# A four-stage transformer block on eight cores: equal feed-forward halves, masks on VectorE, and constants packed in SBUF's layout

## The chip, the cores and the metric

The kernel runs on all 8 cores of one Trainium2 chip as a program written engine by engine: each engine's instruction stream is given by hand, and semaphores order them. The metric is the device time of one execution in microseconds (us), that of the slowest core. There are no collectives: each pair of cores works on one sequence of the batch of four.

## The reference

x has shape (4, 512, 512), all in float32. The cut reference:

```python
x = x + attn_a(layernorm(x), w_qkv, b_qkv, w_dense, b_dense)   # 32 heads of 16, 8 KV heads, rotary base 1e6, scale 1/16, causal
x = x + ffn(layernorm(x), W_base, b_base, A_w, B_w, router_w, cores)
x = x + attn_b(layernorm(x), Wq, Wk, Wv, Wo)                    # same shapes, rotary base 1e4, scale 1/4, causal
x = x + ffn(layernorm(x), ...)                                  # the same weights again

def ffn(x):                                                     # rank 16, 8 experts
    ax, probs = x @ A_w.T, softmax(x @ router_w.T)
    mixed = einsum('bseq,bse->bsq', einsum('bsr,erq->bseq', ax, cores), probs)
    return x @ W_base.T + b_base + (mixed @ B_w.T) * 2.0
```

With 512 tokens the block-sparse pattern of the first attention is plain causality. Layernorm has no scale or shift.

## The kernel before

**Split of the work.** Two cores share a sequence. Each computes the first attention and the first feed-forward for all 512 tokens, as four tiles n = 0 to 3 of 128 tokens, and the second attention and feed-forward for its own 256 tokens (every second one), as two tiles n = 4, 5. Keys and values of the second attention are made for all four tiles. `own_tile(n)` is true for n = 4, 5; `key_tiles(n)` says how many key tiles a query tile sees.

**Arithmetic.** Every projection runs as three products of float32 numbers that are rounded to a shorter form (hi) plus a remainder (lo): hi·hi, hi·lo and lo·hi (`product`, L800 to L819; L810, L812 and L816 are the three). ScalarE rounds weights and turned activations to hi (L632, L621), and VectorE, or for the later weights GpSimd, subtracts to get lo (L1182, L1176, L566). A unit of 512 columns at 128 rows is 12 matmuls.

**Steps.** The letters of `ORDER` name the steps (`LETTERS`, L142): layer norms in three sets (st1/ap1, st2/ap2, st3/ap3: statistics on VectorE L1029 to L1031, a power on GpSimd L523, the offset on VectorE L1037, the application on ScalarE L615), turned activations (xT, xP, cT, fT), QKV and its drain (L1049, L1052), rotary terms (L1055, L542, L1064), splitting and turning of queries and keys (QT, KT), `nat`, the scores in natural layout that only serve to get each row's maximum, MT, the turned maxima (L879), which SP copies as an extra row into QT (L484), S, the scores with keys in the rows, exponentials on ScalarE (L685), PV (L913), ctx, CT and cT (normalised context), O (output projection with residual), then F24, mix, uT, F and L, the feed-forward.

**Maxima and masks.** For `nat` a block of 32 query tokens of four heads sees `keys_of(n, j)` keys. Where two heads' scores fit one PSUM bank of 512 columns (`two_in_bank`: tiles 0 and 1, and tile 4), one unit holds two heads. TensorE adds the mask to these by a product of `sel_sb` with `neg_sb` or `neg_own_sb` (L872), and VectorE takes both heads' maxima by one reduction (L1110). There are 32 such units in tiles 0 and 1 and 16 in tile 4. Where a unit holds one head, VectorE adds the mask `seen_sb` or `seen_own_sb` and takes the maximum in one custom instruction (L1106), which is followed by a read of its accumulator; there are 96 of those.

**Feed-forward.** `wf` holds 512 columns of the base weight, then 24 (16 of A, 8 of the router). F24 is the product with the last 24, 12 matmuls of 24 columns; VectorE copies them (L1153) and takes the router's maximum (L1156); ScalarE's exponential (L690), VectorE's mixture (L1163, L1168), the turned mixture (uT). F is the product with the 512, and L adds the low-rank part to the same bank as one product of 512 columns in full float32 (L995). VectorE adds the residual from one bank of 512 columns (L1147). GpSimd has added the bias to x before (L529).

**Loads.** SP issues all of them. The weights come in 16 chunks (`CHUNKS`), w1 in four of 384 KB, each chunk as rows of 1,536 bytes for w1, two rows per partition. Tables, masks and the identity are ten separate small tensors and more. The second layer's tables have their own semaphore, `layer2_loaded`. TensorE waits for the identity ahead of the first turn, VectorE for tables and masks ahead of the first QKV drain. Before its first turn and between the first two turns TensorE runs products on zeros (`keep_warm`, L920), ten and eight of them, and later four times two on `sel_sb`.

**Order.** `ORDER` spells each engine's steps letter by letter, and nothing else orders them; the four work banks of PSUM are handed out in the order of TensorE's units.

## Time and profile before

| | |
|---|---|
| time, median of 3 runs | 237.05 us (236.91 to 237.28) |
| the profiled execution's own time | 236.28 us |
| its span on the slowest core (core 1) | 234.5 us |
| spans of the eight cores | 230.9 to 234.5 us |
| busy in the span: PE | 219.9 us (94%) |
| DVE | 158.5 us (68%) |
| ACT | 141.5 us (60%) |
| POOL | 72.5 us (31%) |
| read from HBM | 8.91 MB |
| share of the chain that ended last: PE, DVE, DMA | 77%, 10%, 6% |

The span runs from the first to the last instruction of a core; the time contains also what lies around it. PE is TensorE's matmuls, DVE VectorE, ACT ScalarE, POOL GpSimd, and SPq the queue of SyncE, which issues the DMAs. Matmuls overlap: a matmul's duration is longer than the distance to the start of the next, so costs are read from distances of starts, or from the chain of waits, whose pieces don't overlap. The same holds for VectorE's instructions to a lesser degree.

### The profile page before, as it was taken

Reading aid. Unit: us, or ns where it says so; the run is one execution under the profiler, and the core shown is the slowest. Engines: PE = TensorE matmul, PEld = TensorE weight load, DVE = VectorE, ACT = ScalarE, POOL = GpSimd, SP = SyncE. Lnnn points to the kernel's source line nnn. Section 1 sums busy time; section 2 is a strip of 40 time slices with the busy share of each in tenths; the row PEclk is TensorE's granted clock in tenths of the full one; section 3 lists DMA queues with packets and bytes.
Section 4 is the critical chain, followed back from the end, with each engine's and each line's share of the span. In section 5 each row is a group of like instructions: output and inputs, shape, how many; then the busy total and the mean of one; then the engine's idle time right before and its main releaser. Section 6 shows DMA issues by size and latency. Waiting matters only on the chain.

```text
span 234.5 us, 3991 instructions; the slowest of 8 cores (230.9 to 234.5 us)
## 1 busy us (share of the span) xinstructions
PE 219.9 (94%) x1362; PEld 155.4 (66%) x1362; DVE 158.5 (68%) x470; ACT 141.5 (60%) x299; POOL 72.5 (31%) x88
## 2 busy tenths in 40 slices
PE   7559989999999999999999999999999999999983
PEld 5359777874666755567577568887785664756861
DVE  1176994998979899689455606565979998334531
ACT  2550579578775486967926394446569856775130
POOL 3732492349230250510372511333340700000040
PEclk9967999999999999999999999999999999999999
DMA  5986200000510001220022100000000000000002
GB/s 102 310 214 170 90 5 4 3 1 1 191 67 4 0 11 60 67 68 4 0 98 85 46 0 3 0 22 0 27 1 3 3 1 0 4 0 1 0 3 89
DMA packets 7252, 10.32 MB, mean 44 GB/s; under 512 B 2144, under 2 KB 3760, under 8 KB 7232
## 3 DMA queue, kind: packets, MB, share of 16 engines
q1 hardware_dynamic: 7232, 10.06, 14.6%
q8 instruction: 11, 0.18, 0.3%
q14 instruction: 9, 0.07, 0.1%
HBM read 8.91 MB, written 0.52 MB: 40 GB/s over the span
## 4 chain that ended last, share of the span: by engine, by line
PE 77%; DVE 10%; DMA 6%; ACT 3%; SPq 2%; issue 1%; POOL 1%; ACTq 0%
PE scores L894 11%; PE ctx_ps L913 10%; PE work L810 10%; PE work L812 10%; PE work L816 9%; PE work L793 9%; PE work L863 9%; PE scores L899 4%; DMA x_sb<-in_x 3%; DVE rowmax L1110 3%; PE work L995 2%; DMA stage<-in_wf 2%; DVE work L1106 2%; ACT xn L615 1%; DVE stats L1029 1%
## 5 line engine op out<-in xcount | busy, mean ns | idle before, releaser
L685 ACT ACTIVATE probs<-scores 128x512 f32<-128x512 f32 (+1 forms) x128 | 65.9, 572 | 25.1 <-PE scores L894 14.4
L894 PE MATMUL scores<-QT,KT 128*128 128x512 f32 (+1 forms) x128 | 46.4, 427 | 0.2 <-ACT probs L685 0.2
L863 PE MATMUL work<-KT,QT 128*128 128x384 f32 (+11 forms) x144 | 43.0, 383 | 0.9 <-ACT KT L664 0.7
L1106 DVE CUSTOM_DVE_ANT_0 work<-work,seen_sb 128x288 f32<-128x288 f32 (+7 forms) x64 | 34.9, 605 | 4.2 <-PE work L863 3.8
L863 PEld LDWEIGHTS work<-KT,QT 128*128 128x128 f32 x144 | 25.1, 191 | 9.0 <-issue 2.2
L913 PE MATMUL ctx_ps<-probs,V 128*32 128x512 f32 (+1 forms) x256 | 29.9, 574 | 0.0
L542 POOL TENSOR_TENSOR rot<-qk,sin_sb 128x160 f32<-128x160 f32 (+1 forms) x24 | 13.9, 598 | 46.1 <-DVE qk L1052 32.7
L894 PEld LDWEIGHTS scores<-QT,KT 128*128 128x128 f32 x128 | 23.4, 190 | 5.6 <-ACT probs L685 2.4
L523 POOL TENSOR_TENSOR rstd<-veps,neghalf 128x1 f32<-128x1 f32 x14 | 8.5, 605 | 60.2 <-DVE veps L1031 60.2
L810 PE MATMUL work<-w_hi,xT_hi 128*128 128x384 f32 (+1 forms) x64 | 21.2, 347 | 0.3 <-ACT xT_hi L621 0.2
L1110 DVE TENSOR_REDUCE rowmax<-work 128x2 f32<-128x128 f32 (+7 forms) x48 | 19.9, 463 | 1.3 <-PE work L872 0.9
L812 PE MATMUL work<-w_lo,xT_hi 128*128 128x384 f32 (+1 forms) x64 | 19.7, 325 | 0.0
L1106 DVE CUSTOM_DVE_ANT_0 work<-work,seen_own_sb 128x320 f32<-128x320 f32 (+3 forms) x32 | 17.9, 624 | 0.0
L810 PE MATMUL work<-wf_hi,fT_hi 128*128 128x24 f32 (+1 forms) x48 | 15.2, 329 | 0.0
L812 PE MATMUL work<-wf_lo,fT_hi 128*128 128x24 f32 (+1 forms) x48 | 15.1, 327 | 0.0
L607 ACT ACTIVATE QT<-work 128x512 fp32r<-128x512 f32 x24 | 13.1, 599 | 3.1 <-PE work L793 2.7
L793 PE MATMUL work<-ident_sb,xn 128*128 128x128 f32 x56 | 8.9, 288 | 6.3 <-ACT xn L615 6.0
L566 POOL TENSOR_TENSOR w_lo<-stage,w_hi 128x768 fp32r<-128x768 f32 x4 | 7.4, 1850 | 23.0 <-ACT w_hi L632 23.0
L810 PEld LDWEIGHTS work<-w_hi,xT_hi 128*128 128x128 f32 x64 | 13.1, 204 | 2.1 <-issue 1.6
L1029 DVE BATCH_NORM_STATS2 stats<-x_sb 128x6 f32<-128x512 f32 x12 | 8.3, 690 | 8.7 <-DMA x_sb<-in_x 8.6
L615 ACT ACTIVATE xn<-x_sb,offset,rstd 128x512 f32<-128x512 f32 x12 | 9.6, 815 | 7.2 <-DVE offset L1037 7.1
L913 PEld LDWEIGHTS ctx_ps<-probs,V 128*32 128x32 f32 x256 | 6.0, 108 | 11.6 <-issue 6.2
(116 smaller groups left out, 442.5 us busy)
## 6 DMA issues: line engine op xcount, KB each, us to landing
stage<-in_w SPq DMA_DIRECT2D x6, 384.0 KB, 3.1
stage<-in_wd SPq DMA_DIRECT2D x4, 512.0 KB, 6.7
stage<-in_wf SPq DMA_DIRECT2D x2, 536.0 KB, 5.3
x_sb<-in_x SPq DMA_DIRECT2D x4, 256.0 KB, 6.3
probs<-in_w SPq DMA_DIRECT2D x2, 384.0 KB, 7.1
x_own<-x_sb SPq DMA_DIRECT2D x4, 128.0 KB, 2.5
out_x<-x_own SPq DMA_DIRECT2D x2, 256.0 KB, 2.1
b_sb<-in_b SPq DMA_DIRECT2D x1, 384.0 KB, 8.4
```

The costliest lines, as they stand in the source:

```text
L542: ins = nc.gpsimd.tensor_tensor(dst[:, :, e, :], src[:, :, 1 - e, :], tab[:, e, :].unsqueeze(1).to_broadcast([P, heads, HALF]), ALU.mult)
L607: nc.scalar.activation(dst, src, ACT.Copy, scale=scale).then_inc(work_drained[BANK_OF[unit]], 1)
L685: nc.scalar.activation(probs[:, s % RING, lo:hi], scores[:, s % SCORE_BANKS, lo:hi], ACT.Exp).then_inc(exp_done, 1)
L793: ins = nc.tensor.transpose(dst[:, k * P:(k + 1) * P], piece, ident[:])
L810: nc.tensor.matmul(dst, turned[0][:, k, columns], weights[0][:, k, first:first + width], start=(opens and k == pieces[0]), stop=False)
L812: nc.tensor.matmul(dst, turned[0][:, k, columns], weights[1][:, k, first:first + width], start=False, stop=False)
L816: ins = nc.tensor.matmul(dst, turned[1][:, k, columns], weights[0][:, k, first:first + width], start=False, stop=(closes and k == pieces[-1]))
L863: ins = nc.tensor.matmul(bank(unit)[:, 0:len(gs) * keys], QT[:, n % QRING, q, j * P:(j + 1) * P], KT[:, layer, gs[0]:gs[-1] + 1, 0:keys], ...
L894: ins = nc.tensor.matmul(scores[:, s % SCORE_BANKS, lo:hi], KT[:, layer, g, i * P:(i + 1) * P], QT[:, n % QRING, g // 2, lo:hi], start=Tru ...
L913: ins = nc.tensor.matmul(ctx_ps[VW * c:VW * (c + 1), lo:hi], V[:, layer, i, GH * hf + c, :], probs[:, (s + c) % RING, lo:hi], start=(i == ...
L1106: drained(nc.vector.tensor_tensor_reduce(bank(unit)[:, 0:keys], bank(unit)[:, 0:keys], seen[:, BANK - keys:BANK], 1.0, MASKED, ALU.add, AL ...
L1110: drained(nc.vector.tensor_reduce(rowmax[:, hf, e:e + len(gs), gs[0] % GH // 2, j], bank(unit)[:, 0:len(gs) * keys].rearrange("p (g k) -> ...
```

## The change

The kernel changes in five ways.

- **Feed-forward.** The host puts the 24 columns of A and router ahead of the 512 of the base weight, and the product is cut in two of 268 columns: F24 holds the 24 and the left 244 base columns, F the right 268. VectorE drains the left 244 columns into x right behind the router's maximum (and waits there for the bias), F's bank later takes the low-rank part of the right 268 columns on top of its own and that of the left 244 in the bank's free columns, and the residual is two additions.
- **Masks.** The products of `sel_sb` with the masks are gone. VectorE adds the mask in each head's maximum, for units of two heads too: two custom instructions in place of one reduction. `natural` has one matmul per unit. The four times two products ahead of the first maxima run on `eye_sb` and `later_sb`.
- **Packing.** The host lays weights out chunk by chunk as they lie in SBUF, so that a chunk is one row per partition (3,072 bytes for w1). Identity and tables are one tensor (`tables`, 1,792 bytes per partition), the masks two (`masks`, `tails`).
- **Loads.** ScalarE issues `tables` as its first instruction. SP's order is tile 0 of x, chunks 0 and 1, the first half of the bias, tile 1, chunks 2 and 3, the second half of the bias, tile 2, masks, tails, the low-rank weights, tile 3, the two other biases. The waits on `layer2_loaded` are gone; the first QKV drain waits for both mask tensors.
- **Orders.** All five orders are spelled anew. At the start VectorE has both first tiles' statistics and offsets ahead of the four subtractions for w1 (`ababcIIII` for `abaIbIccII`); at the end of TensorE's order the last own tile's output projection comes ahead of F24 of the tile before (`kkmmnnoosvurJsvuJ` for `kkknmsnoouvrJsvuJ`, the letters of maxima left out).

```diff
-        "ccddddgwhhhghhihhhgicjjjdjhhjjhcdghjjhhkihdgjhjjkihhjjhjjhgjhjmmhkknnjhjjmjhoohikhjhjhjhjjhjdjjhhkgjjjmkihhjjj"
+        "ccddddgwhhhghhihhghcjhdjihjhjcdghjjhjjhhkidghjjjhkihjhjjhjhjmmjgjnnkkhjjhohomkihjhjhjhjhjjhjdjjjhhkgjjjmkihhkh"
...
-        "abaIbIccIIddeafedfdhehhahfhbbhhhecdhhfehcdhhhehfldfhhhhhlhmmhlnnhhemfohhhhhhdhhlpmehhhhqfhhhnnlophhhhrqhhlshmm"
+        "ababcIIIIdcdeafedfdhehhfbhhhhhacebhdhhefcdhhhhefldfhhlhhhhmmennhlhfhomhhhhhhpdhhqlmehhhhhhnhnhflophhhqrmhhlshh"
...
             tile(0)
-            sp.dma_start(ident_sb[:], ident).then_inc(ident_loaded, 16)
             chunk(0)
             chunk(1)
+            first_bias(0)
             tile(1)
-            sp.dma_start(b1_sb[:], b1.partition_broadcast(P)).then_inc(b1_loaded, 16)
-            sp.dma_start(cos_sb[:], cos).then_inc(tables_loaded, 16)
-            sp.dma_start(sin_sb[:], sin).then_inc(tables_loaded, 16)
             chunk(2)
             chunk(3)
...
+            first_bias(1)
+            tile(2)
+            sp.dma_start(masks_sb[:], masks).then_inc(masks_loaded, 16)
+            sp.dma_start(seen_both[:, :, BANK - SHARE * QB:BANK], tails).then_inc(masks_loaded, 16)
...
         def _(act):
+            act.dma_start(tables_sb[:], tables).then_inc(tables_loaded, 16)
+
...
-                for unit in units:
-                    if len(unit[4]) == 1:
-                        continue
-                    count = len(unit[4])
-                    dst = bank(unit)[:, 0:count * keys].rearrange("q (g k) -> q g k", g=count)
-                    close_unit(nc.tensor.matmul(dst[:, :, keys - diagonal:keys], sel_sb[:], minus[:, 0:count, :],
-                                                start=False, stop=True), unit)
...
-                    product(step, (fT_hi, fT_lo), tile_columns(n), (wf_hi, wf_lo), HID, FFN_SMALL, ("fT", n))
+                    product(step, (fT_hi, fT_lo), tile_columns(n), (wf_hi, wf_lo), 0, FFN_HALF, ("fT", n))
...
-                    product(step, (fT_hi, fT_lo), tile_columns(n), (wf_hi, wf_lo), 0, HID, ("fT", n), closes=False)
+                    product(step, (fT_hi, fT_lo), tile_columns(n), (wf_hi, wf_lo), FFN_HALF, FFN_HALF, ("fT", n), closes=False)
...
-                    close_unit(nc.tensor.matmul(bank(("F", n)), uT[:, n % 2, :], lora_sb[:], start=False, stop=True), ("F", n))
+                    nc.tensor.matmul(bank(("F", n))[:, 0:FFN_HALF], uT[:, n % 2, :], lora_sb[:, FFN_LEFT:HID], start=False, stop=True)
+                    close_unit(nc.tensor.matmul(bank(("F", n))[:, FFN_HALF:BANK], uT[:, n % 2, :], lora_sb[:, 0:FFN_LEFT],
+                                                start=True, stop=True), ("F", n))
...
+                for place, g in enumerate(gs):
+                    columns = bank(unit)[:, place * keys:(place + 1) * keys]
+                    ins = nc.vector.tensor_tensor_reduce(columns, columns, seen[:, BANK - keys:BANK], 1.0, MASKED, ALU.add, ALU.max,
+                                                         rowmax[:, hf, g % 2, g % GH // 2, j:j + 1])
+                drained(ins, unit)
...
+            def residual_turned(n):
+                unit = ("F", n)
+
+                wait_drained(dve, work_drained, ("F24", n))
+                wait_filled(dve, work_filled, unit)
+                left, right = rows_of(n)[:, 0:FFN_LEFT], rows_of(n)[:, FFN_LEFT:HID]
+                nc.vector.tensor_tensor(left, bank(unit)[:, FFN_HALF:BANK], left, ALU.add)
+                drained(nc.vector.tensor_tensor(right, bank(unit)[:, 0:FFN_HALF], right, ALU.add), unit)
...
+                wait_mark(mark(nc.vector.tensor_copy(f24[:, n % 2, :], bank(unit)[:, 0:FFN_SMALL])))
                 nc.vector.tensor_reduce(negmx[:], f24[:, n % 2, RANK:FFN_SMALL], AX_X, ALU.max,
                                         negate=True).then_inc(negmx_ready, 1)
+                left = rows_of(n)[:, 0:FFN_LEFT]
+
+                dve.wait_ge(bias_added[1], n + 1)
+                drained(nc.vector.tensor_tensor(left, bank(unit)[:, FFN_SMALL:FFN_HALF], left, ALU.add), unit)
```

## Rows read from the trace of the kernel before

**Rows 1.** The cores: span of each and its mean granted TensorE clock.
```profile
core 1: 234.5 us, clock 0.985
...
core 3: 231.2 us, clock 0.993
```

**Rows 2.** The page, part 1: busy us, share of the span, instructions.
```profile
PE 219.9 (94%) x1362; PEld 155.4 (66%) x1362; DVE 158.5 (68%) x470; ACT 141.5 (60%) x299; POOL 72.5 (31%) x88
```

**Rows 3.** Busy time by stretch (stretch, its length, busy us per engine, PEclk, DMA, GB/s).
```profile
28.00:56.00 28.00, 26.61 (x193) 19.95 (x192) 23.91 (x62) 20.83 (x44) 14.17 (x16) 1.00 0.01 3
...
120.00:150.00 30.00, 30.00 (x178) 21.80 (x176) 12.94 (x38) 15.01 (x36) 10.49 (x16) 1.00 0.13 45
...
177.00:186.00 9.00, 8.80 (x54) 5.31 (x53) 8.95 (x30) 8.36 (x18) 4.45 (x2) 1.00 0.02 4
```

**Rows 4.** The chain of waits, 0 to 34 us (start, length, what).
```profile
2.62 7.99 DMA x_sb<-in_x
...
11.81 1.21 POOL rstd L523
...
19.76 0.32 PE work L810
...
20.43 0.17 PE work L812
...
29.14 0.07 PE work L872 x2
```

**Rows 5.** The timeline at the start (start, length, engine, line, operation, shapes, idle before).
```profile
11.65 0.95 DVE L1182 TENSOR_TENSOR w_lo<-stage,w_hi 128x768 fp32r<-128x768 f32 x1
...
14.16 1.12 PE L793 MATMUL work<-ident_sb,xn 128*128 128x128 f32 x4 [4.74 <-ACT xn L615]
...
25.64 0.80 PE L793 MATMUL work<-ident_r,qslot 128*128 128x128 f32 x8
```

**Rows 6.** Busy time by stretch as in rows 3, at the start.
```profile
4.00:6.00 2.00, 2.00 (x6) 1.32 (x4) 1.14 (x4) 0.02 (x1) 0.86 (x2) 1.00 0.71 97
8.00:10.00 2.00, 1.42 (x7) 0.81 (x5) 0.00 (x0) 1.05 (x2) 2.00 (x2) 1.00 1.01 367
16.00:18.00 2.00, 2.00 (x8) 2.00 (x8) 1.95 (x3) 1.58 (x3) 0.00 (x0) 0.50 0.68 102
```

**Rows 7.** The timeline of PE on core 3, at the start.
```profile
12.93 0.91 PE L793 MATMUL work<-ident_sb,xn 128*128 128x128 f32 x4 [3.56 <-ACT xn L615]
```

**Rows 8.** The timeline of PE in an own tile's QKV.
```profile
173.04 0.28 PE L810 MATMUL work<-w_hi,xT_hi 128*128 128x256 f32 x1
173.16 0.29 PE L812 MATMUL work<-w_lo,xT_hi 128*128 128x256 f32 x1
173.29 0.28 PE L810 MATMUL work<-w_hi,xT_hi 128*128 128x256 f32 x1
```

**Rows 9.** The timeline of DVE: masked maxima, and a reduction over two heads.
```profile
56.86 0.50 DVE L1106 CUSTOM_DVE_ANT_0 work<-work,seen_sb 128x288 f32<-128x288 f32 x1
57.28 0.14 DVE L1106 DVE_READ_ACCUMULATOR2_ANT rowmax<- 128x1 f32 x1
...
172.89 0.75 DVE L1110 TENSOR_REDUCE rowmax<-work 128x2 f32<-128x256 f32 x2
173.55 0.28 DVE L1091 TENSOR_TENSOR ropedk<-ropedk,rotk 128x128 f32<-128x128 f32 x1
...
184.82 0.73 DVE L1106 CUSTOM_DVE_ANT_0 work<-work,seen_own_sb 128x512 f32<-128x512 f32 x1
```

**Rows 10.** The chain of waits, 215 to 235 us.
```profile
222.19 0.56 POOL rstd L523
...
226.13 0.11 PE work L810
...
227.37 0.23 PE work L810
...
230.16 1.14 PE work L995 x2
```

More of the change, by code:

```diff
@@ L265, in wait_drained, with program @@
     eng.wait_ge(work_drained[BANK_OF[unit]], USE_OF[unit] + 1)
-def program(nc, x, w1, b1, w2, wd, bd, wf, bf, cores_t, bw_t, cos, sin, cosk, sink, ident, sel, neg, neg_own,
-            eye, later, later_own, tail, tail_own, out):
+def program(nc, x, w1, b1, w2, wd1, wd2, bd, wf, bf, cores_t, bw_t, tables, masks,
+            tails, out):
     with ExitStack() as ctx:
@@ L853, in natural @@
             def natural(n, hf, j, pair):
-                keys, diagonal, layer = keys_of(n, j), key_step(n), layer_of(n)
-                minus = neg_own_sb if own_tile(n) else neg_sb
+                keys, layer = keys_of(n, j), layer_of(n)
                 last_keys = [("KT2", t) for t in range(key_tiles(n))][-SHARE:] if own_tile(n) else [("KT", n, hf)]
-                units = natural_units(n, hf, j, pair)
-                for unit in units:
+                for unit in natural_units(n, hf, j, pair):
                     gs = unit[4]
@@ L1231, in _ @@
                 elif kind == "L":
-                    residual(("F", *at), 1)
+                    residual_turned(*at)
                 elif kind == "st3":
@@ L1323, in ungrouped, with by_chunk @@
         return w[:, :QPG].reshape(HID, -1), w[:, QPG].reshape(KV, -1), w[:, QPG + 1].reshape(KV, -1)
+    def by_chunk(matrix, w):
+        parts = [w[first * P:end * P, lo:hi].reshape(end - first, P, hi - lo).swapaxes(0, 1).reshape(P, -1)
+                 for name, lo, hi, first, end in CHUNKS if name == matrix]
+        return np.stack(parts)
     arr = np.asarray
```

155 lines of the change are left out of this document (59 added, 96 removed).

## The prediction

> **What bounds the kernel now.** I read the cores first. The program runs on eight and the slowest counts: core 1, 234.5 us from first to last instruction, in an execution of 236.28 us, so 1.8 us lie around the span; the median of three runs is 237.05, 0.77 above that execution [rows 1]. The page's first part shows TensorE (PE) busy 94% of the span and VectorE (DVE) 68% [rows 2]. The table by stage tells where DVE is near its limit as well: busy 23.9 of 28 us between 28 and 56, and 8.95 of 9 us between 177 and 186; from 120 to 150 PE has no idle time and DVE 17 us of it [rows 3]. Last I read the chain of waits, for what ends which wait. Four places matter here.
>
> The first is the start. The second tile of x is issued at 2.62 and is there at 10.6; a power on POOL takes 1.21 us, and with statistics, offset and the step on ScalarE (ACT) PE gets its next work at 14.16, after 4.74 idle us [rows 4, 5]. Then its granted clock is at the lower level (0.50, 1.2 GHz): the 384-column products stand 0.32 us apart until 19.9, and then 0.17 [rows 4, 6]. The second is DVE in the maxima of the first two tiles and the third DVE in those of the first own tile [rows 3]. The fourth is the tail, where the last tile's feed-forward stands alone [rows 10].
>
> That a shift at the start reaches the end can be read off the cores of this same execution: core 3 had that next PE work at 12.93, 1.2 earlier, and a mean clock of 0.993 for 0.985 (1.9 us of the span at full clock made good); its span is 3.3 us shorter, 1.2 + 1.9 [rows 1, 7].
>
> **The change part by part.** *The start.* Ahead of the second x tile there were 1.34 MB (x, identity, two chunks, itself). Now there are x, two chunks, half of the bias and itself, 1.47 MB, and 0.23 MB of tables on ACT's queue beside them. Against that, the chunks come in rows of 3 KB for rows of 1.5 KB, and ten of SP's 26 issues ahead of the shift DMAs go, three of them ahead of w1's second half. The window from 8 to 10 us moved 367 GB/s and that from 4 to 6 only 97 [rows 6], so form and issue cost more there than bytes. The landing is not shown: the bounds are 1.2 us later (0.36 MB more at 300 GB/s) and 2.6 us earlier (1.70 MB at the mean of those two rates, 7.3 us, behind the first issue at 0.7, give 8.0). I take 1.0 earlier, between the two. Behind it, DVE's order now has the second tile's statistics and offset ahead of all four w_lo subtractions. The power took 1.21 us beside such a subtraction, and 0.56 in the tail with none beside it [rows 4, 5, 10]: 0.65 less. The subtractions (0.95 each [rows 5]) come later by that: the first ends some 3.65 us behind the landing, the fourth 6.6. PE has its first product at landing + 3.65 for + 4.3. PE's idle stretch is then from 9.4 to about 12.4, 3.0 us, where core 3 had 3.56 and core 1 4.74, and both have less than a full mean clock [rows 1, 5, 7], core 1 its lower level right behind [rows 6]. At the higher level QKV's first tile then ends at landing + 8.0, bounded by the fourth subtraction, and the second tile's at + 12.2 (24 products at 0.173); before, PE turned to the next step after 25.5 [rows 5], + 14.9. So 2.7 us go if the clock holds, and 0.65 if it falls. Start: -1.0 - 2.7 = -3.7; ends 0 and -5.2.
>
> The Trainium skill, "DMA: Bandwidth & Descriptors", section "Issuing engines are not separate DMA queues", says that DMAs of several engines run on the same 16 DMA engines and save only the sequencer's time; by it the tables buy no bandwidth, and x's first tile lands later by up to their own 0.7 us, an estimate. No row before shows ACT issuing. By the rule alone the landing would be 1.2 later, which is the first rival.
>
> *Feed-forward as 268 + 268 columns.* Per tile 12 products of 24 columns at 0.11 us and 12 of 512 at 0.233 go: 1.32 + 2.80 = 4.12 us [rows 10]. In come 24 of 268. The nearest row is 256 columns at 0.12 to 0.125 [rows 8]; I take 0.122: 2.93. So 1.19 us a tile, bounded by the 24-column step of 0.11 (1.48) and by the 384-column step of 0.173 (nothing) [rows 4, 10]. For the four tiles of the first layer this lies where PE has no idle time: -4.8. The low-rank product splits into 268 and 244 columns and takes as long in sum; nothing for it. DVE gets a left half of 244 columns in F24's drain and two halves for one residual, some 0.45 us a tile, hidden in 17 us of idle time in 120 to 150 [rows 3]; uncovered, 1.8.
>
> The Trainium skill, "TensorE: Matmul & The Clock Gate", section "Wait — 56ns, not 53.3ns?", has matmuls start N ÷ 2.4 GHz + 2.5 ns apart and never under about 25 ns. By it the 24-column products would have been nearly free (12 × 0.025) and there would be little to fold; this trace differs, with 0.11 each, as each brings a load of 128 weight columns [rows 10]. By the same page 268 columns take 0.114, and the gain would be 1.38 a tile.
>
> *Tail.* The last tile's F24 gets longer (1.46 for 1.32), its F shorter (1.46 for 2.80). Router, mixture and turn follow F24: F24 starts at 225.4 as before, PE ends F at 228.3, the mixture is ready at 228.4, so the low-rank product starts at 229.1 and not at 230.16 [rows 10]. The residual in two halves costs 0.1. The own tile's F24 leaves the place between the last two context turns, where DVE's normalisation would otherwise have been waited for: 0.2. The other tile's feed-forward covers a chain of norm steps and gives nothing. Tail: -1.2; ends -0.4 and -1.6.
>
> *Masks on VectorE.* On PE 48 mask products in pairs go, 0.07 us a pair [rows 4]: 1.7 us; I count none, since they lie where DVE ends the waits. On DVE one reduction over two heads (a step of 0.33 us for 256 columns) becomes two masked ones, each with its accumulator read: a step of 0.42 for 288 columns, and 0.23 more for 512, so 0.12 + 0.00103 per column [rows 9]. Two of 128 take 0.50 for 0.33; I take 0.16 more a unit. Widths under 288 are not in the trace; from below the price is nothing, from above each takes 0.42 whatever its width. Tiles 0 and 1 have 32 units: 5.1 us, in a stage where DVE idles 4.1 [rows 3]: +1.0, ends 0 and 5.1. The first own tile has 16: 2.6 us, of which some 1.6 fit ahead of the stretch at 177 that DVE fills: +1.0, ends 0 and 2.6. Behind a longer maximum wait its work bank, then PE's turn of the maxima, the two shift DMAs and the scores.
>
> *Loads and waits.* The waits for the second layer's tables go; nothing waited for them, so nothing. Masks now gate the first QKV drain; they are the tenth issue on SP and 3.2 MB deep, which the mean rate above places near 14 us, ahead of a drain at 16. SP's second half puts wf's chunks earlier among the shift DMAs; ACT's wait for them was off PE's path. Nothing for these; they are in the range. The rewritten orders of all engines I can't price from rows; I take nothing, from -1.5 to +1.5.
>
> **Sum.** -3.7 - 4.8 - 1.2 + 1.0 + 1.0 = -7.7. From 236.28 that is 228.6; with the 0.77 by which the median stands above that execution, 229.4.
>
> **The rivals.** *The clock still falls.* x's second tile lands when it did or up to 1.2 later, PE idles 3.6 us or more again and only the 0.65 remain: 229.4 + 3.05 = 232.4, to 233.6. For it: more bytes ahead of the tile, a second queue beside them, and that both cores in rows 5 and 7 fell. Against it: larger rows and fewer issues.
>
> *VectorE finds room.* DVE has 76 us without work in all, 17 of them from 120 to 150 [rows 2, 3]. If the new orders spread the maxima, +2.0 goes and the pairs' 1.7 on PE count: 225.7.
>
> *VectorE becomes the bound, slower than before.* One mechanism: narrow masked maxima don't get cheaper than 0.42, the step of the narrowest row [rows 9]. A unit then costs 0.84 for 0.37 on average in tiles 0 and 1 and for 0.41 in the own tile: 32 × 0.47 + 16 × 0.43 = 21.9 us against 5.7 of room, 16.2 in place of 2.0: 243.6. It decides from 0.32 us more a unit. Against it: from 512 to 288 columns the time falls by 0.23 us, in step with the width.
>
> *The halves don't pay.* If 268 columns run at the 384-column step, F24 and F take 4.15 us together: no -4.8 and no tail: 235.3. Against it is the 256-column row.
>
> **Chances.** Forecast 0.45; clock falls 0.25; VectorE finds room 0.15; VectorE the bound 0.08; halves don't pay 0.07. The range takes the first three with the ends of the orders, and the last up to its time: 225.3 to 235.3. A difference of 0.2% (0.5 us) is about what a measurement here can tell from none. Faster 0.90, within it 0.02, slower 0.08.
>
> **What the profile would show.** Right at the start: DVE's second statistics before 10 us, granted clock 1.0 throughout, QKV's fourth product group ended by 22. Right in the feed-forward: 144 products of 268 columns in steps of about 0.12, the last low-rank product 1.1 us nearer to F24. Masks: steps of 0.15 to 0.38 us for 32 to 256 columns, DVE near 170 us busy in all. Wrong: the clock's low level at 14 us, DVE idle-free from 28 to 60 with PE waiting for maxima, or steps of 0.17 for 268 columns.

## The result and the profile after

The changed kernel takes 237.62 us (median of 20 runs), the kernel before 236.50 (20 runs beside those). The ratio is 1.0045, with a 95% interval of 1.0025 to 1.0066: slower by 0.45%, 1.1 us, where 229.4 was forecast and 235.3 was the range's upper end. The profiled execution took 238.04 us, 2.4 around a span of 235.6 on core 5.

The page of the changed kernel, parts 1 and 4 (busy us, share, instructions; shares of the chain of waits), against rows 2:

```profile
PE 216.9 (92%) x1326; PEld 154.8 (66%) x1326; DVE 165.5 (70%) x626; ACT 141.5 (60%) x299; POOL 71.5 (30%) x87
...
DMA packets 4804, 10.23 MB, mean 43 GB/s; under 512 B 976, under 2 KB 1696, under 8 KB 4784
...
PE 66%; DVE 17%; DMA 8%; issue 3%; ACT 3%; POOL 1%; SPq 1%; DVEq 0%; ACTq 0%
```

TensorE (PE) is busy 3.0 us less than before and is yet done later: its share fell from 94 to 92%. Of the chain, 8% are now DMA and 17% VectorE (DVE), for 6 and 10% before. The timeline of core 5 shows the first place, the landing of the second x tile:

```profile
2.58 0.71 SPq L443 DMA_DIRECT2D x_sb<-in_x  x1
...
11.40 0.69 DVE L1006 BATCH_NORM_STATS2 stats<-x_sb 128x6 f32<-128x512 f32 x1 [3.48 <-DMA x_sb<-in_x]
...
12.57 0.55 POOL L512 TENSOR_TENSOR rstd<-veps,neghalf 128x1 f32<-128x1 f32 x1 [0.33 <-DVE veps L1008]
```

It is issued as early as before (2.58 for 2.62) and used at 11.40. Over the eight cores that time is 10.5 to 11.6, before it was 9.2 to 10.6. The first tile is later too: used at 3.8 to 5.9 (mean 4.7), before at 3.5 to 3.9 (3.7). On core 5, and on core 1 before:

```profile
5.87 0.69 DVE L1006 BATCH_NORM_STATS2 stats<-x_sb 128x6 f32<-128x512 f32 x1 [5.87 <-DMA x_sb<-in_x]
```

```profile
3.89 0.69 DVE L1029 BATCH_NORM_STATS2 stats<-x_sb 128x6 f32<-128x512 f32 x1 [3.89 <-DMA x_sb<-in_x]
```

The power is back at 0.55 us, as rows 10 had it and not as rows 4. The second place is further on in the same timeline:

```profile
14.87 1.45 SPq L440 DMA_DIRECT2D stage<-in_wd  x2
...
25.22 1.06 ACT L620 ACTIVATE wd_hi<-stage 128x1024 fp32r<-128x1024 f32 x1 [8.30 <-DMA stage<-in_wd]
26.48 1.06 ACT L620 ACTIVATE wd_hi<-stage 128x1024 fp32r<-128x1024 f32 x1 [0.21 <-DMA stage<-in_wd]
27.45 0.29 ACT L699 ACTIVATE ident_r<-tables_sb 128x128 fp32r<-128x128 f32 x1
27.65 0.61 ACT L626 ACTIVATE qslot<-roped 128x512 fp32r<-128x512 f32 x1
28.49 0.42 DVE L1049 TENSOR_TENSOR qslot<-roped,qslot 128x256 fp32r<-128x256 f32 x1 [4.87 <-ACT kslot L631]
29.16 1.23 PE L781 MATMUL work<-ident_r,qslot 128*128 128x128 f32 x8 [4.04 <-issue]
```

ScalarE (ACT) stands 8.30 us in front of the rounding of chunk 4, the first half of wd, until it has landed. Behind that in its order are the rounded identity and the first split of q. VectorE waits 4.87 us for it and TensorE 4.04, with its first turn of q at 29.16; before, it was at 25.64 [rows 5]. No operation of TensorE in this stretch uses wd. On cores 1 and 2 the rounding could start at 21.2 and 20.5, TensorE had no such wait, and their spans are 229.7 and 229.0; on core 5 it started at 25.2, and its span is 235.6. So part of the loss is in the spread: the spans of the eight cores are up to 6.6 us apart, 3.6 before, and their mean is 232.8 in both profiled executions. The table by stage (stretch, its length, busy us of PE, PEld, DVE, ACT, POOL, granted clock, DMA share, GB/s) has the answer to rows 3 and 6:

```profile
28.00:56.00 28.00, 25.71 (x138) 17.93 (x138) 25.30 (x144) 17.50 (x39) 8.90 (x11) 0.88 0.01 2
120.00:150.00 30.00, 30.00 (x201) 21.55 (x201) 14.91 (x45) 19.27 (x44) 10.09 (x12) 1.00 0.16 49
177.00:186.00 9.00, 8.77 (x50) 5.06 (x48) 9.00 (x42) 5.95 (x14) 3.21 (x3) 1.00 0.05 16
28.00:32.00 4.00, 2.84 (x12) 1.82 (x12) 3.47 (x10) 2.90 (x8) 1.48 (x2) 0.60 0.00 0
32.00:36.00 4.00, 4.00 (x15) 2.40 (x15) 2.57 (x20) 0.83 (x2) 1.00 (x2) 0.55 0.03 6
16.00:18.00 2.00, 2.00 (x8) 1.99 (x7) 1.69 (x2) 0.92 (x2) 0.00 (x0) 0.50 0.98 125
```

The lower level of the clock is there at 16 to 18 as before, and behind the 4 idle us it comes a second time, 0.60 and 0.55 from 28 to 36, where rows 3 had 1.00. On cores 1 and 2 it stays at 1.00 from 24 to 40. The feed-forward in halves, on TensorE's timeline:

```profile
127.56 0.28 PE L798 MATMUL work<-wf_hi,fT_hi 128*128 128x268 f32 x1
127.68 0.28 PE L800 MATMUL work<-wf_lo,fT_hi 128*128 128x268 f32 x1
127.80 0.29 PE L798 MATMUL work<-wf_hi,fT_hi 128*128 128x268 f32 x1
```

The steps are 0.12 to 0.125. The masked maxima of two heads, from the chain of waits:

```profile
39.00 0.09 DVE work L1083
39.15 0.09 DVE work L1083
39.30 0.12 DVE work L1083
39.48 0.12 DVE work L1083
...
40.03 0.16 DVE work L1083
40.24 0.16 DVE work L1083
```

They stand 0.15, 0.18 and 0.21 to 0.22 us apart for 32, 64 and 96 columns. The last two products ahead of the output, against 230.16 and 1.14 in rows 10:

```profile
231.10 0.72 PE work L972 x2
231.82 0.43 PE work L973 x2
```

F24 starts at 227.22 there, so from it to the low-rank product it is 3.9 us, and before it was 4.75 (225.41 to 230.16).

### The profile page after: what moved, and what is told of

Read it like the earlier page. It is cut to its first block, busy times and chain, and to the rows that moved or that the text cites. A ratio compares the mean times of both kernels' runs of the same rounds, so it can differ in the third digit from the quotient of the medians.

```text
span 235.6 us, 4062 instructions; the slowest of 8 cores (229.0 to 235.6 us)
## 1 busy us (share of the span) xinstructions
PE 216.9 (92%) x1326; PEld 154.8 (66%) x1326; DVE 165.5 (70%) x626; ACT 141.5 (60%) x299; POOL 71.5 (30%) x87
## 4 chain that ended last, share of the span: by engine, by line
PE 66%; DVE 17%; DMA 8%; issue 3%; ACT 3%; POOL 1%; SPq 1%; DVEq 0%; ACTq 0%
PE scores L871 11%; PE ctx_ps L890 11%; PE work L849 10%; PE work L781 9%; DVE work L1083 6%; PE work L798 6%; PE work L804 6%; PE work L800 6%; DMA stage<-in_wd 4%; PE scores L876 4%; DMA x_sb<-in_x 4%; DVE rowmax L1083 2%; PE scores L897 1%; DVE stats L1006 1%; PE work L972 1%
## 5 line engine op out<-in xcount | busy, mean ns | idle before, releaser
L1083 DVE CUSTOM_DVE_ANT_0 work<-work,seen_both 128x64 f32<-128x64 f32 (+15 forms) x192 | 79.1, 484 | 4.8 <-PE work L849 4.7
L849 PE MATMUL work<-KT,QT 128*128 128x384 f32 (+11 forms) x144 | 44.2, 391 | 1.3 <-ACT KT L652 0.7
L531 POOL TENSOR_TENSOR rot<-qk,tables_sb 128x160 f32<-128x160 f32 (+1 forms) x24 | 14.2, 612 | 51.8 <-DVE qk L1029 39.1
L1083 DVE DVE_READ_ACCUMULATOR2_ANT rowmax<- 128x1 f32 x192 | 27.6, 146 | 0.0
L876 PE MATMUL scores<-masks_sb 128*128 128x512 bf16 (+1 forms) x64 | 21.3, 336 | 0.0
L798 PEld LDWEIGHTS work<-w_hi,xT_hi 128*128 128x128 f32 x64 | 12.5, 196 | 3.0 <-DVE rowmax L1083 1.4
L781 PE MATMUL work<-ident_r,qslot 128*128 128x128 f32 x96 | 10.4, 254 | 4.0 <-issue 4.0
L781 PE MATMUL work<-tables_sb,xn 128*128 128x128 f32 x56 | 9.2, 290 | 5.2 <-ACT xn L603 5.0
L876 PEld LDWEIGHTS scores<-masks_sb 128*128 128x128 bf16 x64 | 6.1, 96 | 10.8 <-issue 8.8
L781 PEld LDWEIGHTS work<-ident_r,qslot 128*128 128x128 f32 x96 | 9.4, 144 | 5.7 <-issue 5.2
L555 POOL TENSOR_TENSOR wd_lo<-stage,wd_hi 128x1024 fp32r<-128x1024 f32 x4 | 9.6, 2396 | 10.9 <-ACT wd_hi L620 10.9
```

Of the source, the lines that this page charges most:

```text
L531: ins = nc.gpsimd.tensor_tensor(dst[:, :, e, :], src[:, :, 1 - e, :], tab[:, e, :].unsqueeze(1).to_broadcast([P, heads, HALF]), ALU.mult)
L781: ins = nc.tensor.transpose(dst[:, k * P:(k + 1) * P], piece, ident[:])
L798: nc.tensor.matmul(dst, turned[0][:, k, columns], weights[0][:, k, first:first + width], start=(opens and k == pieces[0]), stop=False)
L849: close_unit(nc.tensor.matmul(bank(unit)[:, 0:len(gs) * keys], QT[:, n % QRING, q, j * P:(j + 1) * P], KT[:, layer, gs[0]:gs[-1] + 1, 0:ke ...
L876: ins = nc.tensor.matmul(scores[:, s % SCORE_BANKS, lo:lo + mask.shape[-1]], eye_sb[:], mask[:], start=False, stop=True)
L1083: ins = nc.vector.tensor_tensor_reduce(columns, columns, seen[:, BANK - keys:BANK], 1.0, MASKED, ALU.add, ALU.max, rowmax[:, hf, g % 2, g ...
```

## The experiments

A ratio is that to the kernel before, run beside it, with its 95% interval; 1% is 2.37 us. A difference of two ratios has about 0.8 to 1 us to either side. All but the first are told by what they add to or take from another kernel.

**The late rounding.** The changed kernel, ScalarE's roundings of chunks 4 and 5 moved behind its first three splits:

```diff
-        "bcIbIIIcIIffgfgbigcfbijcjjjgjjwjjiffgjjjijjjjjgnnjjjjfijjjjjjjjjjgjijjIIjjjjqnjjjnfjjgijjjjjjrqjjjjIIjjjsjjjij"
+        "bcIbIIIcffgfgIIbigcfbijcjjjgjjwjjiffgjjjijjjjjgnnjjjjfijjjjjjjjjjgjijjIIjjjjqnjjjnfjjgijjjjjjrqjjjjIIjjjsjjjij"
```

> The changed kernel, but ScalarE rounds the first output-projection weights (chunks 4 and 5) behind the first three splits of queries and keys and not ahead of them. Theory A (ScalarE stands still until chunk 4 has landed, at 20.5 to 25.2 us by core, and TensorE behind it): no wait of TensorE on the slowest core at 25 us (4.0 us in the changed kernel), granted clock 1.0 from 24 to 36 us; the cores that had no such wait had spans of 229.0 and 229.7 us, so all cores end near 229 to 232 and the time is 231.5 to 234. Theory B (VectorE's masked maxima between 30 and 60 us hold the rest, whatever goes before them): the wait goes, but the time stays at 236.5 to 237.6. Theory C (the new orders of the later stages lose what the halves gain): as B, with the loss behind 60 us.

Measured: 235.33 us, 0.9963 (0.9934 to 0.9991), so 0.0082 or 1.9 us less than the changed kernel. The early rounding is a cause of its loss, but the kernel without it is still far from 229.4. Theory A was right on the wait of 4.0 us, which is gone, but not on what follows: TensorE waits 1.5 us for minus_max instead, and the clock falls on all eight cores between 32 and 40 us. Core 1 of it:

```profile
32.00:36.00 4.00, 1.70 (x9) 1.08 (x8) 2.99 (x29) 3.69 (x7) 0.00 (x0) 1.00 0.00 0
36.00:40.00 4.00, 3.95 (x21) 3.09 (x21) 3.07 (x16) 2.32 (x5) 0.51 (x2) 0.65 0.01 2
```

(I is a rounding, f and g are a tile's splits of q and k.) **The early rounding alone**, in the kernel before:

```diff
-        "bcIIbcIIffgfgibbgciIjwfjjjjcgjjjiffIgjjijjjjjgjIIjnnjjjfijjjjjjjjjgjijjjjjfjjjjjnInIqjjjgjjijjjrjjjjjqjjjjIjjj"
+        "bcIIbcIIIIffgfgibbgcijwfjjjjcgjjjiffgjjijjjjjgjIIjnnjjjfijjjjjjjjjgjijjjjjfjjjjjnInIqjjjgjjijjjrjjjjjqjjjjIjjj"
```

> The kernel before, with only the roundings of chunks 4 and 5 on ScalarE moved ahead of the first split of queries and keys. Theory A: chunk 4 was issued at 16.95 and took 9.2 us, so ScalarE is held to 26.1, rounds two chunks (1.04 each) and turns to the first split at 28.5 for 23.3; TensorE stands some 4 us and may fall to its lower clock level: time 239 to 243. Theories B and C: no change, 236 to 237.

Measured: 246.61 us, 1.0443 (1.0401 to 1.0485), +10.5 us, 3.6 above Theory A's upper end. On its slowest core the timeline reads as in the changed kernel:

```profile
24.82 1.06 ACT L632 ACTIVATE wd_hi<-stage 128x1024 fp32r<-128x1024 f32 x1 [9.12 <-DMA stage<-in_wd]
```

The price is five times as high here as in the changed kernel. Two things differ. The wait is longer: the rounding starts at 24.7 in the mean of the cores (22.8 in the changed kernel), while the second x tile is there earlier, so the distance from there to the first turn of q grows by 4.5 us (2.2 there). And nothing is got back behind it, where the changed kernel gets 2.0 back (both by the table of stretches further down).

**VectorE's masks alone**, in the kernel before, with its orders (the mask products of L872 go, the reduction over two heads becomes two masked ones):

```diff
-                drained(nc.vector.tensor_reduce(
-                    rowmax[:, hf, e:e + len(gs), gs[0] % GH // 2, j],
+                for place, g in enumerate(gs):
+                    ins = nc.vector.tensor_tensor_reduce(columns, columns, seen[:, BANK - keys:BANK], 1.0, MASKED, ALU.add, ALU.max,
...
```

> The kernel before, with only the masks of two-head units moved from TensorE to VectorE (orders unchanged). Theory A with the prediction's prices: 0.16 us more of VectorE in each of 48 units, of which 2.0 us show, less up to 1.7 us of mask products on TensorE: 236 to 238.5. Theory B: the whole loss against the prediction is here, +6 to +8: 242.5 to 244.5.

Measured: 241.3 us, 1.0220 (1.0188 to 1.0253): +5.2, between the two theories. On core 0 TensorE waits 0.2, 0.4 and 0.3 us for maxima between 29 and 33 us and 2.5 us in all up to 60, where it waited 0.5 us for them before. And behind the first three of these waits its granted clock falls, which it did not before. Core 0 of this kernel, then core 0 of the kernel before (the form of the table by stage):

```profile
32.00:36.00 4.00, 3.50 (x18) 2.99 (x18) 4.00 (x38) 2.43 (x5) 3.02 (x3) 0.59 0.01 2
36.00:40.00 4.00, 4.00 (x15) 2.53 (x14) 0.85 (x2) 3.85 (x9) 0.00 (x0) 0.56 0.02 4
```

```profile
32.00:36.00 4.00, 3.85 (x30) 2.98 (x31) 2.92 (x9) 3.68 (x7) 2.66 (x3) 1.00 0.01 2
36.00:40.00 4.00, 4.00 (x26) 3.31 (x24) 1.97 (x5) 4.00 (x10) 0.61 (x1) 1.00 0.02 4
```

On each of the eight cores the mean clock from 30 to 42 us is 0.72 or 0.86.

**Only the own tile's 16 units** of them:

```diff
+                if len(gs) == 2 and not own_tile(n):
+                    keys = keys_of(n, j)
+                    drained(nc.vector.tensor_reduce(
...
```

> The kernel before with masks on VectorE in the 16 units of the first own tile alone (both changed 48: +5.2 us). Theory A (each stage pays its price where VectorE ends the waits: the first two tiles 32 x 0.16 and the own tile 16 x 0.16 plus lost clock at 30 to 36 us in the first): +0.5 to +1.5 us, so some 4 of the 5.2 lie in the first two tiles. Theory B (the own tile's stage, 8.95 of 9 us busy, is what pays): +2.5 to +4.

Measured: 236.7 us, 1.0028 (1.0009 to 1.0046): +0.7. So 4.5 of the 5.2 are lost in tiles 0 and 1.

**Masks back on TensorE**, on top of the late rounding (its mask products are there again and VectorE reduces two heads at once, the masks' tables packed with the others):

```diff
+                    close_unit(nc.tensor.matmul(dst[:, :, keys - diagonal:keys], sel_sb[:], minus[:, 0:count, :],
+                                                start=False, stop=True), unit)
...
```

> The first experiment's kernel with the masks of two-head units back on TensorE (their tables packed into the same mask tensor, 0.05 MB more). Theory A (the masks on VectorE cost 5.2 us with the old orders, and the new ones hide only a part): 2 to 5 us under the first experiment, 230.5 to 233.5. Theory B (the new orders were made for VectorE's masks and hide them; TensorE's 48 mask products cost 1.7 us there): 0 to 2 us over it.

Measured: 234.33 us, 0.9924 (0.9903 to 0.9945), 0.9 us less than with VectorE's, again between the two theories, and hardly more than the measurement can tell. In the new orders the same masks cost about a fifth of what they cost in the old ones.

**The old feed-forward**, 24 + 512 columns, on top of the late rounding:

```diff
-                    product(step, (fT_hi, fT_lo), tile_columns(n), (wf_hi, wf_lo), 0, FFN_HALF, ("fT", n))
+                    product(step, (fT_hi, fT_lo), tile_columns(n), (wf_hi, wf_lo), HID, FFN_SMALL, ("fT", n))
...
```

> The first experiment's kernel with the feed-forward as before, 24 and 512 columns and one residual. Theory A with the prediction's prices: 4.8 us for the first layer's four tiles and some 1.2 in the tail come back, so 4.8 to 6.0 us slower than the first experiment. Theory C (the halves gain nothing because VectorE's additions and the waits on the bias eat it): within 0.5 us of the first experiment.

Measured: 240.96 us, 1.0202 (1.0168 to 1.0236): 5.7 us more, the worth of the halves with the tail.

**The second x tile earlier**, on top of the late rounding:

```diff
             tile(0)
             chunk(0)
+            tile(1)
             chunk(1)
             first_bias(0)
-            tile(1)
```

> The first experiment's kernel with SP's second tile of x issued third (behind chunk 0) and not fifth. Theory A (the second tile is late because the tables on ACT's queue and half the bias go ahead of it; it was there at 10.8 to 12.5 us where the kernel before had it at 9.2 to 10.6): 0.58 MB less ahead of it, so 1.5 to 2.5 us earlier, first QKV product 3.6 us behind it unless chunk 0 is late; time 1.5 to 2.5 us under the first experiment. Theory B (the start is bound by the chunks and their subtractions): chunk 1 and with it QKV come as late as before: within 0.5 us of the first experiment.

Measured: 233.42 us, 0.9888 (0.9861 to 0.9914), 1.8 us less. The tile is used at 7.9 to 9.0. On the slowest core it is then GpSimd (POOL) that holds the layer norm: its power could start at 9.1, but it first does its clearing of buffers (its timeline, core 2):

```profile
8.97 1.81 POOL L502 MEMSET qslot<- 128x2048 f32 x1
...
11.39 0.55 POOL L512 TENSOR_TENSOR rstd<-veps,neghalf 128x1 f32<-128x1 f32 x1
```

**The tables on SP's queue**, on top of the late rounding:

```diff
             tile(0)
+            sp.dma_start(tables_sb[:], tables).then_inc(tables_loaded, 16)
...
-            act.dma_start(tables_sb[:], tables).then_inc(tables_loaded, 16)
```

> The first experiment's kernel with the tables issued by SP behind the first tile of x, and none by ScalarE. Theory A (a second queue beside SP's takes bandwidth from the first tile and order from the second): the first tile is there up to 0.7 us earlier, the second no later than in the first experiment; time the same within 0.5 us or up to 1 us less. Theory B (the second queue adds bandwidth): the second tile comes 0.5 to 1 us later, and the time rises by as much.

Measured: 235.89 us, 0.9997 (0.9969 to 1.0026), 0.8 us more than the kernel with ScalarE's queue by the ratios, and the two intervals overlap. The second tile was used at 10.4 to 12.7 here and at 10.8 to 12.5 there (means 11.5 and 11.6). The first tile is another matter: 3.4 to 3.8 here (mean 3.65), as in the kernel before, and 4.1 to 6.2 there (mean 5.0). So the tables on ScalarE's queue delay the first tile by 1.3 us, and nothing that can be told in the time hangs on it: the second comes at the same time either way.

**The clock term**, 18 products of zeros in place of 8 while TensorE waits for the second tile, on top of the late rounding:

```diff
-WARM_START, WARM_SECOND, WARM_MAXIMA = 10, 8, 2
+WARM_START, WARM_SECOND, WARM_MAXIMA = 10, 18, 2
```

> The changed kernel with ScalarE's rounding of chunks 4 and 5 behind the first splits, and 18 products of zeros in place of 8 while TensorE waits for the second x tile (2.1 us more of them at full clock). It measures the clock term of the prediction by itself, 2.05 us for QKV's start at the higher level in place of the lower one. Theory: TensorE's granted clock stays at 1.0 through 14 to 20 on most cores, and the late landing remains: 1.5 to 2 us faster than the kernel with 8, ratio to before 0.988 to 0.990. Rival: the time gained at the start is waited for again at 28 to 36 us, where TensorE waits for VectorE's maxima: 0.994 to 0.997. If the extra products run into the time that the tile would have had, no gain or a loss of up to 1 us.

Measured: 234.3 us, 0.9913 (0.9882 to 0.9945), 1.2 us less, between theory and rival. Core 5 of it at 16 us:

```profile
16.00:18.00 2.00, 2.00 (x11) 2.00 (x12) 1.89 (x4) 1.11 (x3) 0.00 (x0) 1.00 1.05 267
...
32.00:36.00 4.00, 2.55 (x14) 2.29 (x15) 1.65 (x15) 2.82 (x7) 0.00 (x0) 0.55 0.01 2
```

The level holds through QKV (on core 3 alone, where the tile came at 12.2, it still fell). The second fall, at 32 to 36, is there as without the extra products. On the seven cores that held it, the first turn of q comes 12.3 to 12.6 us behind the tile, near the prediction's 12.2. On the seven cores of the first experiment where the level fell, it comes 13.1 to 14.5 behind, where the prediction took 14.9 less 0.65. So the held clock is worth 1.3 us at the start, not the 2.05 of the sum; the whole kernel's 1.2 has 1.0 to either side.

**The new orders alone**, all five in the kernel before, first with ScalarE's early roundings (the edit is the part of the change's diff that holds the orders; the first line of TensorE's):

```diff
-        "ccddddgwhhhghhihhhgicjjjdjhhjjhcdghjjhhkihdgjhjjkihhjjhjjhgjhjmmhkknnjhjjmjhoohikhjhjhjhjjhjdjjhhkgjjjmkihhjjj"
+        "ccddddgwhhhghhihhghcjhdjihjhjcdghjjhjjhhkidghjjjhkihjhjjhjhjmmjgjnnkkhjjhohomkihjhjhjhjhjjhjdjjjhhkgjjjmkihhkh"
...
```

> The kernel before with the changed kernel's five orders (TensorE, VectorE, ScalarE, GpSimd, the shift DMAs) and nothing else: 24 + 512 columns, all masks of two heads on TensorE, its old loads in their old order. Prediction as on record: orders are worth nothing, -1.5 to +1.5, and the second tile's statistics ahead of the subtractions gain 0.65, so 235.2 to 237.7. Theory now: ScalarE's rounding of chunks 4 and 5 ahead of the first split costs here nearly what it cost when it alone was put into the old orders (+10.5), since the chunks are loaded in the old, later order; the rest of the orders gives at most 2 back: 244 to 248. If the time is under 240, that cost depended on the old orders of the other engines.

Measured: 243.75 us, 1.0317 (1.0286 to 1.0348). Then **without the early roundings**, that is with the first edit above besides:

> The kernel before with the changed kernel's orders, ScalarE's with the roundings of chunks 4 and 5 behind the first three splits; everything else as before (24 + 512 columns, masks of two heads on TensorE, old loads). With those roundings early it took 1.0317. Theory: the other four orders and the rest of ScalarE's are worth nothing here, as the prediction had it, within 0.5%: 0.995 to 1.005, so 235.3 to 237.6. Rival: the new orders cost by themselves, since the changed kernel with the old feed-forward and the masks back on TensorE comes, by the runs so far, to about 1.016: 1.010 to 1.018, that is 238.8 to 240.7. Then the loads (rows of 3 KB, tables on ScalarE's queue) are worth little.

Measured: 238.14 us, 1.0071 (1.0045 to 1.0096): +1.7 us, between the two expectations. The first shows a loss of 7.5 that the changed kernel's ordering brings to the kernel before, of which 5.8 is the rounding. Where the 1.7 lie, the waits of TensorE between 30 and 60 us and the table by stage of core 0 of the second tell:

```profile
PE work L863 <- ACT minus_max L607: 1.6, 1, 1.6
```

```profile
32.00:34.00 2.00, 1.34 (x14) 1.30 (x14) 0.62 (x2) 1.04 (x3) 0.00 (x0) 1.00 0.00 0
34.00:36.00 2.00, 1.97 (x9) 1.49 (x8) 1.11 (x3) 1.37 (x5) 0.00 (x0) 0.51 0.02 4
36.00:38.00 2.00, 2.00 (x10) 1.63 (x10) 1.93 (x7) 0.81 (x2) 1.27 (x2) 0.63 0.00 0
```

Here the first turned maxima are at 30.0. The kernel before has them at 32.5 on core 1; the same stretch of it:

```profile
32.50:40.50 8.00, 7.71 (x56) 6.17 (x55) 4.92 (x17) 7.40 (x16) 3.31 (x4) 1.00 0.01 3
```

In the new order too little stands between the turn of the maxima and the next product in its bank: TensorE waits 1.6 us for ScalarE to read it, in 30 to 38 it is idle for 1.8 us in all (0.3 before), and its clock is at the lower level for most of the four us behind. That is some 3 us. All eight cores have this wait of 1.6 and a mean clock of 0.79 from 30 to 38. At the start the new orders give 1.2 back (below). That the 3 us hang on this one place is read from the traces; no run has an order that differs there alone.

**Orders and halves**: the last kernel with the change's 268 + 268 columns, so that it still lacks the early roundings, the new loads and VectorE's masks:

```diff
-                    product(step, (fT_hi, fT_lo), tile_columns(n), (wf_hi, wf_lo), HID, FFN_SMALL, ("fT", n))
+                    product(step, (fT_hi, fT_lo), tile_columns(n), (wf_hi, wf_lo), 0, FFN_HALF, ("fT", n))
...
```

> The same with the feed-forward as 268 + 268 columns. It differs from the changed kernel with late roundings and TensorE's masks (0.9924) only in the loads: what the host packs, their order on SP, tables on ScalarE's queue. Theory: the halves are worth the 5.6 us they were worth on top of the new loads, so 0.0237 under the kernel without them; and the loads alone lose the 1 to 1.5 us by which the second tile is later in the new ones: 0.972 to 0.988, 229.8 to 233.6. Rival: the old loads, with more packets, bring the later chunks so late that the new orders wait for them: 0.995 to 1.01.

Measured: 232.39 us, 0.9815 (0.9780 to 0.9851): 6.1 us less than without the halves. And the kernel that differs from it in the loads alone (how they are packed, their order, their queue and what waits for them) is the one with masks back on TensorE, 0.9924: the new loads cost 2.6 us.

**Putting the good ones together.** Late rounding, second x tile ahead of the second chunk, masks on TensorE (their three edits are shown above):

> Three edits of the changed kernel together: ScalarE's rounding of chunks 4 and 5 behind the first splits, the second x tile loaded ahead of the second chunk, and the masks of two heads on TensorE again. Each of the last two was measured alone on top of the first: -1.9 and -1.0. If they work in different places (start; stage of the maxima), they add up: ratio to before 0.9963 - 0.0075 - 0.0039 = 0.985, 232.7 us or a little less. If the time that the earlier start frees is waited for again where VectorE ends the waits, the lighter VectorE gives more than 1.0 here: 0.980. If both do the same thing (they both shorten the wait for VectorE's maxima around 30 us), they don't add: 0.989.

Measured: 232.21 us, 0.9828 (0.9790 to 0.9866): the two gains add up at least (0.985 by the sum; 0.980, the expectation for more than that, is inside the interval too). It is some 4 us faster than the kernel before, as is the one with orders and halves on the old loads, 0.9815. Between these two the loads are again the only difference, now with the second x tile early, and it is 0.3 us, with 1.2 to either side. So with the tile moved the new loads neither gain nor cost anything that can be told. With the tile early the masks come into the way: on the slowest core, 4, VectorE's first drain of QKV waits for them.

```profile
19.44 0.22 DVE L1040 TENSOR_TENSOR V<-work,b_sb 128x64 f32<-128x64 f32 x1 [2.08 <-DMA seen_both<-in_tails]
```

Two more cores have such a wait, of 1.4 and 1.9 us. In the kernel with the tile in its late place none has. With 14 products of zeros in place of 8 besides:

```diff
-WARM_START, WARM_SECOND, WARM_MAXIMA = 10, 8, 2
+WARM_START, WARM_SECOND, WARM_MAXIMA = 10, 14, 2
```

> The kernel with the three edits together (ScalarE's rounding later, the second x tile ahead of the second chunk, masks of two heads on TensorE; 0.9828 to before), and 14 products of zeros in place of 8 ahead of the second tile's turn. In the profiled run without the extra products four cores had QKV's first products at 1.2 GHz and four at 2.4, and the slowest core, 4, had no low level there. Theory: the level is held on all cores, but the slowest core gains nothing from it by itself; the median of many runs, in which other cores are the slowest, gains part of the 1.2 us that ten more products gave alone: ratio 0.978 to 0.982. Rival: the tile now lands so early that the products on cores with a late warm-up delay QKV's start: 0.984 to 0.987.

Measured: 232.28 us, 0.9846 (0.9829 to 0.9863): no further gain. It lies in the rival's range, but not apart from the 0.9828 without the extra products.

Not tried: the changed kernel in the old orders, and the halves alone in the kernel before. The old orders can't take the halves as they are: VectorE's drain of F24 of the first own tile would wait for a bias that GpSimd adds only behind the second own tile's power, and that power waits for statistics that VectorE has behind the drain. So the worth of the halves is known in the new orders alone.

## Why the prediction was wrong

The kernels form a path from before to after, each one part away from the last. As a part's worth depends on the others, another path would have given other steps:

| step | ratio | us |
|---|---|---|
| new orders, roundings late | 1.0071 | +1.7 |
| + halves | 0.9815 | -6.1 |
| + new loads | 0.9924 | +2.6 |
| + masks on VectorE | 0.9963 | +0.9 |
| + roundings early (the change) | 1.0045 | +1.9 |

They are differences of ratios with intervals of 0.002 to 0.004 to either side, so each has about 1 us of its own. The measured +1.1 for the sum's -7.7 is a miss of 8.8 us, and the terms account for it but for 0.1: 5.65 in the loads (+2.6 for -3.05), 4.25 in the orders (+3.6 for -0.65), -1.1 in the masks and -0.1 in the halves and the tail. Neither of the first two alone would have carried the time past 235.3.

The profiled executions, one of each kernel, show in which stretch each lies. The figures are means over the eight cores in us. The columns are the first use of the second x tile, the time from there to the first turn of q, on to the first turned maxima, on to the first low-rank product, and on to the last:

| kernel | x tile | q turned | maxima | low-rank | last |
|---|---|---|---|---|---|
| before | 9.8 | 14.6 | 6.8 | 93.9 | 103.9 |
| masks on VectorE, old orders | 9.6 | 14.2 | 7.5 | 97.5 | 104.4 |
| roundings early, old orders | 9.5 | 19.1 | 10.1 | 94.7 | 103.9 |
| new orders, roundings late | 9.4 | 13.4 | 6.8 | 96.9 | 104.0 |
| new orders, roundings early | 9.4 | 18.7 | 9.9 | 94.2 | 104.0 |
| orders and halves | 9.6 | 13.5 | 6.8 | 96.0 | 99.0 |
| + new loads | 11.1 | 13.6 | 6.8 | 96.1 | 99.0 |
| + masks on VectorE | 11.6 | 13.5 | 7.3 | 95.5 | 99.6 |
| after | 11.1 | 15.7 | 9.0 | 93.5 | 99.4 |

**One step that failed** is "The rewritten orders of all engines I can't price from rows; I take nothing, from -1.5 to +1.5". They cost 1.7 us by themselves and 1.9 more with the early roundings in the changed kernel, +3.6 in all; on the old loads it was 7.5. The early roundings could have been read off the full diff: the new order of ScalarE, shown in the first experiment, has those of chunks 4 and 5 ahead of its first split, they are late among SP's issues, and ScalarE stood for 8.30 us with the split behind it. The stall (+2.2 to the first turn of q, +1.7 to the maxima) takes the place of the later wait for minus_max (-2.0): the kernel with late roundings has that wait, of 1.5 us, on all eight cores, the changed kernel on none. On the old loads the stall is 5.3 to the first turn of q and 2.7 come back; in the old orders, which have no wait for minus_max, nothing does. Of the orders' own 1.7, the 3.0 lost between the maxima and the first low-rank product are the row of 96.9 for 93.9, and the 1.2 gained ahead of the first turn of q the row of 13.4 for 14.6. Of that gain 0.65 is VectorE's statistics ahead of the subtractions, as forecast: in the changed kernel TensorE's first product came 3.6 us behind the start of the statistics (11.40 and 14.98 on core 5; 4.3 before), for 3.65 in the sum.

**The other, and the larger one,** is the landing: "I take 1.0 earlier, between the two". It came 1.3 later, at 11.1 for 9.8, as the rival on the clock had it with 1.2. The early end of the bounds took 232 GB/s for all 1.70 MB ahead, the mean of a slow and a fast stretch. But the cores moved only 137 to 188 in the first 8 us before and 170 to 182 after. With the new loads the mean over the cores rose from 164 to 176, 7%, while the bytes ahead of the tile rose by more: 1.47 MB for 1.34, and 0.23 of tables beside. What part of the 7% is the larger rows was not tried by itself. The rest of the term hung on the landing. "So 2.7 us go if the clock holds" did not come about, as the clock fell, and where it was made to hold it was worth 1.3 and not 2.05. The new loads cost 2.6 where 3.05 of gain were in the sum (1.0, and 2.05 for a clock that holds). By the table they cost it in the landing: 1.5 there and 0.2 in all behind it. (These are means of the cores, the 2.6 is the time of the slowest, and its interval takes in both.) 1.8 comes back with the tile alone moved ahead, and 2.3 where the masks are on TensorE, which leaves 0.3 with 1.2 to either side. The masks that now gate the first drain cost nothing there, as long as the tile is late. The Trainium skill, "DMA: Bandwidth & Descriptors", section "Issuing engines are not separate DMA queues", had the landing right in direction, as a second issuing engine buys no bandwidth. The run with the tables on SP's queue agrees: the second tile came no later (10.4 to 12.7 for 10.8 to 12.5), and the first 1.3 earlier, where the prediction's estimate was 0.7.

**The rival** "the clock still falls" had the landing, the fallen level and the 0.65, and gave 232.4 to 233.6. It misses what the orders cost. With the early roundings out, the changed kernel took 235.33, still 1.7 above its end. Its picture of one idle stretch of 3.6 us or more ahead of the second tile holds on four of the eight cores (4.0 to 4.7). On the others the first tile's delay split it, into 1.8 to 3.2 us ahead of the first tile's turn and 1.6 to 2.1 ahead of the second's, and the clock was at 0.50 from 16 to 18 there too.

**The feed-forward and the tail** came out as forecast: -6.0 in the sum, 6.1 on the old loads and 5.7 on the new ones, with steps of 0.12 to 0.125 for the 0.122 taken. By the Trainium skill, "TensorE: Matmul & The Clock Gate", section "Wait — 56ns, not 53.3ns?", the step would be 0.114; the trace is 0.006 to 0.011 above it. The last low-rank product is 0.9 us nearer to its F24, for the 1.1 forecast.

**The masks** were right in the price of one (0.15, 0.18, 0.22 for 32, 64, 96 columns by 0.12 + 0.00103 a column: 0.153, 0.186, 0.219), and VectorE's busy time of 165.5 is under the 170 given. What they cost depends on the orders: +5.2 in the old ones, where 4.5 in the first two tiles is near that term's upper end of 5.1 and 0.7 in the own tile is under its 1.0, and +0.9 in the new ones, for +2.0 in the sum. That the sum was within 1.1 of the latter is in part luck: it added up room in VectorE's time, while what costs in the traces is that TensorE waits and its clock then falls, which the term did not hold. By the table the masks cost 4.3 us from the first turn of q to the first low-rank product in the old orders. In the new ones, where TensorE waits in that stretch already, for ScalarE, and its clock falls already, they cost nothing there and 0.6 in the last column. That this is why they are cheap there is read from the traces, not tried by itself.

One slip of the sum played no part: the range's lower end of 225.3 does not follow from its own rule, which gives 225.7 - 1.5 = 224.2.

## What to carry to other kernels

Where a change rewrites the orders of in-order engines, walk through the first dozen steps of each and set beside every one the landing of the transfer it waits for: a rounding of data for later, put ahead of the first splits, here held three engines. Price a change of bytes at the rate of the stretch in which they move, not at the best rate of the trace. A local saving whose place keeps TensorE without a gap, as the halves, came out within 0.4 us of its forecast; the savings ahead of a wait did not, so forecast these by what waits next.

## What was not expected of the hardware

A wait of TensorE has a second price. Behind 4.0 idle us in the changed kernel the granted clock was 0.60 and 0.55 over the next eight, and behind a wait of 1.6 and one of 0.6 in the kernel with the new orders and late roundings it was 0.51 and 0.63 over four, after a full 1.00 before. In the kernel before, with waits of 0.7 and 0.5 in that stretch, it stayed at 1.00 on all eight cores. Ten more products of zeros in an idle stretch of the start brought 1.2 us by the median and left this second fall as it was; in the combined kernel 6 more brought nothing.

That the same operations on VectorE cost 5.2 us in one order of the engines and 0.9 in another, with the same number of each, was not expected either; nor that one early pair of roundings costs 1.9 in one kernel, 5.8 in a second and 10.5 in a third.
